# The orders of all engines written anew in a cross-attention and feed-forward kernel

**Trace summary.** One profiled execution on the slowest core, in us unless ns is written; L12 is line 12 of the kernel. 1 busy time (PEld: TensorE's weight loads), 2 busy tenths in 40 slices (PEclk: granted clock), 3 DMA queues, 4 the chain that ended last, 5 costly groups with the idle time before them and its releaser, 6 DMA issues.

```text
span 116.3 us, 1820 instructions; the slowest of 8 cores (113.1 to 116.3 us)
## 1 busy us (share of the span) xinstructions
PE 100.0 (86%) x726; PEld 78.0 (67%) x726; DVE 63.0 (54%) x107; ACT 44.0 (38%) x58; POOL 47.7 (41%) x35
## 2 busy tenths in 40 slices
PE   4930799959999999999995189999996999999991
PEld 4920799958998987698863053776665888464460
DVE  1306859898004530686289437596382578756031
ACT  4302367708544468996930527008001003021000
POOL 4001000570998567999599999700000010100000
PEclk9999558999999999999999855999999999999999
DMA  3789999998987744568400990000000000010222
GB/s 94 162 252 298 276 315 361 330 265 290 259 217 203 206 149 168 180 194 211 147 0 12 376 339 0 0 0 0 0 0 6 0 0 0 0 58 32 90 96 90
DMA packets 5944, 16.51 MB, mean 142 GB/s; under 512 B 560, under 2 KB 1072, under 8 KB 5936
## 3 DMA queue, kind: packets, MB, share of 16 engines
...
...
## 4 chain that ended last, share of the span: by engine, by line
PE 70%; DVE 12%; DMA 7%; ACT 4%; issue 2%; SPq 1%; POOL 1%; ACTq 0%
PE s_all L731 11%; PE bank_a L633 10%; PE bank_b L633 10%; PE bank_b L700 10%; PE bank_a L700 8%; DMA raw<-kvx 7%; PE bank_y L681 5%; PE s_all L651 5%; PE bank_d L684 3%; DVE xn L443 3%; DVE kvx_s L263 2%; PE s_all L667 2%; PE s_all L597 1%; ACT kvx_s L342 1%; DVE xt L449 1%
## 5 line engine op out<-in xcount | busy, mean ns | idle before, releaser
L263 POOL TENSOR_TENSOR wq_s<-raw,wq_s 128x1024 fp32r<-128x1024 f32 x8 | 19.1, 2399 | 6.8 <-ACT wq_s L342 6.8
L313 POOL TENSOR_TENSOR rstd<-ve,minus_half 128x1 f32<-128x1 f32 x4 | 2.9, 719 | 44.8 <-DVE ve L433 44.8
L263 POOL TENSOR_TENSOR wo_s<-raw,wo_s 128x1024 fp32r<-128x1024 f32 x8 | 18.9, 2385 | 0.0
L464 DVE TRANSPOSE_TENSOR_REDUCE block_max<-s_all 128x32 f32<-128x1024 f32 x8 | 9.6, 1229 | 14.1 <-PE s_all L651 14.1
L700 PE MATMUL bank_a<-wo_s,y_s 128*128 128x512 f32 x48 | 12.6, 400 | 1.4 <-DVE y_s L511 1.4
L597 PE MATMUL s_all<-kvx_s 128*128 128x256 f32 x48 | 8.7, 325 | 5.4 <-DVE kvx_s L263 5.4
L731 PE MATMUL s_all<-ffn_s,xnt 128*128 128x512 f16 (+1 forms) x64 | 13.3, 366 | 0.0
L633 PE MATMUL bank_a<-xt,wq_s 128*128 128x256 f32 x96 | 12.9, 287 | 0.1
L633 PE MATMUL bank_b<-xt,wq_s 128*128 128x256 f32 x96 | 12.7, 287 | 0.0
L633 PEld LDWEIGHTS bank_b<-xt,wq_s 128*128 128x128 f32 x96 | 11.9, 191 | 1.0 <-issue 1.0
L633 PEld LDWEIGHTS bank_a<-xt,wq_s 128*128 128x128 f32 x96 | 11.9, 191 | 0.9 <-issue 0.6
...
## 6 DMA issues: line engine op xcount, KB each, us to landing
...
```

What stands on the lines that cost most here:

```text
L263: engine.tensor_tensor(raw_part(i, LO), raw_whole(i), raw_part(i, HI).bitcast(F32), ALU.subtract).then_inc(done, 1)
L464: dve.tensor_reduce(block_max[:, 2 * h:2 * h + 2, HI, :], s_all[:, 2 * h:2 * h + 2, :].rearrange("p u (c s) -> p u c s", s=HD), AX, ALU.ma ...
```

**Timings so far.**

- median of 3 runs: 117.17 us (116.94 to 117.49)
- the profiled execution: 118.1 us, span of its slowest core (6) 116.3 us
- spans of the 8 cores: 113.1 to 116.3 us
- busy in the span: TensorE, VectorE, GpSimd, ScalarE: 100.0, 63.0, 47.7, 44.0 us
- bytes moved: 16.51 MB, mean 142 GB/s
- start of TensorE's work: 18 idle transposes 1.53 to 4.91 us, K/V chunk 0 to 7.0 us
- landing of the constants: 8.6 us behind their issue at 19.01 us
- pieces on TensorE at full clock, from the chain of waits: K/V chunk 1.44, `add_max` 0.44, `attend` pair (both halves) 1.94, `project` part of 12 matmuls 2.72, four transposes 0.44 us
- `attend` pair of unit 2, at the reduced clock: 69.39 to 72.94 us

**Computes.**

```python
Q = layernorm(x) @ Wq + bq          # 32 heads of 32, 16 x 128 tokens, 1024 wide
K = ctx @ Wk + bk; V = ctx @ Wv + bv  # 8 heads of 32
w = softmax(Q K^T / sqrt(32))       # 4 query heads share a K/V head
x = x + (w V) @ Wo + bo
x = x + scale * (ei(layernorm(x)) @ kernel)   # last 205 columns times -4
```

**Modification.** All five tables are written anew; no function changes. The work is the same, with two additions: two more idle transposes at the start (20 for 18), and 16 idle transposes between K/V chunks 0 and 1. GpSimd makes the low parts of K/V chunks 1, 3, 4, 6 and 7 (raw 2, 4, 5, 7, 8), which VectorE made, and VectorE makes that of raw 24, which GpSimd made. The first x is loaded behind raw 2 instead of ahead of it, the second ahead of raw 6 instead of behind it, the constants one place later. In the attention the pieces are cut and placed differently.

```diff
-N_WARM = 18
+N_WARM = 20
...
 LOADS = (
-    ("raw", 0), ("raw", 1), ("x", 0), ("raw", 2), ("raw", 3), ("raw", 4), ("raw", 5), ("raw", 6), ("x", 1),
-    ("raw", 7), ("raw", 8), ("raw", 9), ("raw", 10), ("raw", 11), ("raw", 12), ("const", 0), ("raw", 13),
+    ("raw", 0), ("raw", 1), ("raw", 2), ("x", 0), ("raw", 3), ("raw", 4), ("raw", 5), ("x", 1), ("raw", 6),
+    ("raw", 7), ("raw", 8), ("raw", 9), ("raw", 10), ("raw", 11), ("raw", 12), ("raw", 13), ("const", 0),
...
 POOL_STEPS = (
-    ("inv_std", 0), ("inv_std", 1), ("split_lo", 9), ("split_lo", 10), ("split_lo", 11), ("split_lo", 12),
...
+    ("split_lo", 2), ("inv_std", 0), ("split_lo", 4), ("split_lo", 5), ("inv_std", 1), ("split_lo", 7),
...
 DVE_STEPS = (
...
+    ("split_lo", 0), ("split_lo", 1), ("x_stats", 0), ("split_lo", 3), ("x_norm", 0), ("make_masks",),
+    ("x_stats", 1), ("split_lo", 6), ("x_norm", 1), ("xt_out", 0, 0), ("xt_out", 0, 1), ("xt_out", 1, 0),
...
+    ("inverse", 2), ("y_norm", 2), ("spread_max", 3), ("x2_add", 1), ("y_lo", 2), ("split_lo", 24),
...
 PE_STEPS = (
-    ("kv_chunk", 0), ("kv_chunk", 1), ("transpose_x", 0, 0), ("transpose_x", 0, 1), ("kv_chunk", 2),
...
+    ("kv_chunk", 0), ("keep_warm", 16), ("kv_chunk", 1), ("kv_chunk", 2),
...
```

More of the change, by code:

```diff
@@ L76 @@
[L76 to L84, removed]
+    ("split_hi", 0), ("split_hi", 1), ("split_hi", 2), ("split_hi", 3), ("split_hi", 4), ("split_hi", 5),
+    ("xt_out", 0, 0), ("split_hi", 6), ("split_hi", 7), ("xt_out", 0, 1), ("split_hi", 8), ("split_hi", 9),
@@ new lines @@
+    ("xt_out", 1, 0), ("split_hi", 10), ("xt_out", 1, 1), ("split_hi", 11), ("k_out", 0), ("k_out", 1),
+    ("split_hi", 12), ("q_out", 0), ("q_out", 1), ("split_hi", 13), ("split_hi", 14), ("q_out", 2),
+    ("exps", 0, 0), ("exps", 0, 1), ("q_out", 3), ("split_hi", 15), ("q_out", 4), ("split_hi", 16),
+    ("split_hi", 17), ("split_hi", 18), ("q_out", 5), ("y_out", 0), ("exps", 1, 0), ("exps", 1, 1),
+    ("q_out", 6), ("split_hi", 19), ("split_hi", 20), ("q_out", 7), ("exps", 2, 0), ("exps", 2, 1),
@@ L85 @@
+    ("y_out", 1), ("split_hi", 21), ("split_hi", 22), ("split_hi", 23), ("y_out", 2), ("split_hi", 24),
+    ("exps", 3, 0), ("exps", 3, 1), ("scale_ffn",), ("y_out", 3), ("x2t_out", 0, 0), ("x2t_out", 0, 1),
+    ("x2t_out", 1, 0), ("x2t_out", 1, 1),
 )
 DVE_STEPS = (
-    ("make_masks",), ("split_lo", 0), ("split_lo", 1), ("x_stats", 0), ("split_lo", 2), ("x_norm", 0),
-    ("split_lo", 3), ("split_lo", 4), ("xt_out", 0, 0), ("split_lo", 5), ("xt_out", 0, 1), ("split_lo", 6),
-    ("x_stats", 1), ("split_lo", 7), ("x_norm", 1), ("split_lo", 8), ("xt_out", 1, 0), ("xt_out", 1, 1),
@@ L99 @@
-    ("ffn_out", 0, 0), ("x2t_out", 1, 0), ("x2t_out", 1, 1), ("ffn_out", 0, 1), ("ffn_out", 1, 0),
-    ("ffn_out", 1, 1), ("ffn_out", 1, 2),
+    ("split_lo", 0), ("split_lo", 1), ("x_stats", 0), ("split_lo", 3), ("x_norm", 0), ("make_masks",),
+    ("x_stats", 1), ("split_lo", 6), ("x_norm", 1), ("xt_out", 0, 0), ("xt_out", 0, 1), ("xt_out", 1, 0),
+    ("xt_out", 1, 1), ("v_out", 0), ("v_out", 1), ("key_max", 0, 0), ("key_max", 0, 1), ("spread_max", 0),
+    ("totals", 0), ("inverse", 0), ("key_max", 1, 0), ("key_max", 1, 1), ("y_norm", 0), ("spread_max", 1),
@@ L101 @@
+    ("y_lo", 0), ("key_max", 2, 0), ("key_max", 2, 1), ("totals", 1), ("spread_max", 2), ("inverse", 1),
+    ("y_norm", 1), ("y_lo", 1), ("key_max", 3, 0), ("key_max", 3, 1), ("totals", 2), ("x2_add", 0),
+    ("inverse", 2), ("y_norm", 2), ("spread_max", 3), ("x2_add", 1), ("y_lo", 2), ("split_lo", 24),
+    ("x2_add", 2), ("totals", 3), ("inverse", 3), ("y_norm", 3), ("y_lo", 3), ("x2_add", 3), ("x2_add", 4),
[3 rows of a table added]
+    ("ffn_out", 0, 1), ("ffn_out", 1, 0), ("ffn_out", 1, 1), ("ffn_out", 1, 2),
 )
@@ L103 @@
 PE_STEPS = (
-    ("kv_chunk", 0), ("kv_chunk", 1), ("transpose_x", 0, 0), ("transpose_x", 0, 1), ("kv_chunk", 2),
[L105 to L117, removed]
+    ("kv_chunk", 0), ("keep_warm", 16), ("kv_chunk", 1), ("kv_chunk", 2),
+    ("transpose_x", 0, 0), ("transpose_x", 0, 1), ("kv_chunk", 3), ("kv_chunk", 4), ("kv_chunk", 5),
@@ new lines @@
+    ("transpose_x", 1, 0), ("transpose_x", 1, 1), ("kv_chunk", 6), ("kv_chunk", 7), ("q_head", 0, 0, 8),
+    ("q_head", 1, 0, 8), ("q_head", 2, 0, 2), ("scores", 0), ("q_head", 2, 2, 8), ("q_head", 3, 0, 2),
+    ("turn_max", 0), ("q_head", 3, 2, 7), ("add_max", 0), ("q_head", 3, 7, 8), ("q_head", 4, 0, 3),
+    ("attend", 0, 0), ("attend", 0, 1), ("q_head", 4, 3, 4), ("scores", 1), ("q_head", 4, 4, 8),
+    ("q_head", 5, 0, 6), ("turn_max", 1), ("q_head", 5, 6, 8), ("q_head", 6, 0, 3), ("add_max", 1),
@@ new lines @@
+    ("q_head", 6, 3, 8), ("q_head", 7, 0, 1), ("scores", 2), ("q_head", 7, 1, 3), ("attend", 1, 0),
+    ("attend", 1, 1), ("q_head", 7, 3, 4), ("project", 0, 0, 1), ("turn_max", 2), ("q_head", 7, 4, 8),
+    ("add_max", 2), ("project", 0, 1, 2), ("scores", 3), ("attend", 2, 0), ("project", 0, 2, 3),
+    ("attend", 2, 1), ("project", 0, 3, 4), ("project", 1, 0, 3), ("turn_max", 3), ("project", 1, 3, 4),
+    ("project", 2, 0, 2), ("add_max", 3), ("project", 2, 2, 4), ("attend", 3, 0), ("attend", 3, 1),
```

17 lines of the change are left out of this document (9 added, 8 removed), and 6 rows, old and new, of the table DVE_STEPS.

**Outcome.** The edit saved 6.2% of the run time.

The changed kernel took 110.12 us (median of 4 runs, 109.22 to 110.28) against 117.18 us before; the ratio is 0.938, with a 95% interval of 0.932 to 0.944. 111.0 us was forecast, in a range of 109.4 to 114.0. All ratios in this document leave out executions that were slow as a whole or in which cores 0 to 3 or 4 to 7 were together held at a lower clock, so that `e5_x_first` rests on one execution of seven, `e7_unfill_unit2` on two of six and the repeated changed kernel on three of six. The profiled execution took 110.26 us, its slowest core's span is 108.5 us.

The account below looks back on a forecast made before the run. TensorE was taken as the bound, 100.0 us busy in 116.3. Gains of 1.5 (start) and 5.5 (attention) made 7.0 us off the profiled 118.1, so 111.1; 111.0 us was predicted, range 109.4 to 114.0 over the rivals.

Parts of the forecast that it names:

- The two-part sum: Whole kernel: 1.5 us from the start and 5.5 from the attention, 7.0 us off the profiled execution.
- The attention's term: From `q_head` 0 to `project`: 5.4 us of waits and 2.6 of half clock go, 2.0 and 0.5 come: 5.5 us.
- the start's term: Up to `q_head` 0 on core 6: it starts at 27.15 us in place of 28.67, a gain of 1.5 us.
- Raw 7 lands at 19.66 as before: Loads at the start: raw 7 lands at an unchanged time, from which GpSimd's chain to `q_head` 0 was computed.
- The half clock of K/V chunks 1 to 2 costs nothing: Start, TensorE: the lower clock there adds no time, since the supply sets the pace.
- The meeting of the engines: Start, `x_norm` 1 against GpSimd's raw 7: whoever is first excludes the other; VectorE taken as first by 0.2 us.
- GpSimd is first: Start, alternative branch: `x_norm` 1 ends at 23.1 us and `q_head` 0 starts at 27.9, a gain of 0.8 us.
- Giving GpSimd half of the low parts: Start: mutual exclusion speaks against this split, but decides only between `q_head` 0 at 27.15 and 27.9 us.
- The waits of unit 2: Attention, TensorE: 0.15 us left for `mx`, 1.3 for `exps` 2, and 0.25 for `y_lo` 1.
- The clock in unit 3: Attention: full clock taken, 2.6 us gained; the rival that it falls again gave 113.6 us, chance 0.14.
- a clock of 0.50 past 60 us: Attention: named in advance as one of the observations that would show the forecast wrong.
- The correction from 7.0 to 6.2 us: Whole kernel: a median run likely has less half clock to win back, so 111.0 us, not 7.0 off 117.17.

Follow-up runs that it names:

- e5_x_first: The changed kernel with the old load order (first x ahead of raw 2, second behind raw 6, constants ahead of raw 13): ratio 0.964 to the kernel before.
- e7_unfill_unit2: The changed kernel with half of `q_head` 7 put ahead of `turn_max` 2, so nothing stands between `turn_max` 2 and `add_max` 2: ratio 0.967 to the kernel before.
- e9_x1_late: The changed kernel with only the second x loaded behind raw 6 again: ratio 0.963 to the kernel before.
- e3_no_idle: The changed kernel without the 16 idle transposes between K/V chunks 0 and 1: ratio 0.940 to the kernel before.
- e8_x0_first: The changed kernel with only the first x loaded ahead of raw 2 again: ratio 0.953 to the kernel before.

**Why the prediction was right, and where it was not.**

The direction and the range held, and 111.0 is 0.9 us above the measured 110.1. Some luck is in the sum, 7.0 us against 7.1 measured: it had 0.8 too little for the start and 0.5 too much for the attention.

- *The two-part sum*, 1.5 and 5.5 us. Shown: parts of 2.3 and 5.0 us that add. The attention's term holds within 0.5. From `q_head` 0 to the end I had 109.3 - 27.15 = 82.1 us for core 6; it took 81.7.
- *The step that missed is the start's term*, "a gain of 1.5 us" with `q_head` 0 at 27.15: 2.3 us were measured for the start alone (1.5 to 3.1, so the forecast lies at the edge), and `q_head` 0 began at 25.58 on core 6, and 2.4 us earlier than before in the mean of the cores. The way of the chain on core 6 was as forecast, from raw 7 through GpSimd to the first low part of Wq. The root of the miss is "Raw 7 lands at 19.66 as before": on core 6 it was there at 18.5 us. That is 1.2 of the 1.6 us. The 19.66 was no fixed point either, as in the same trace of before raw 7 had landed by 17.35 us on core 0. The other 0.4 us: GpSimd began it at 19.43, 0.1 behind its high part, where I had it wait 0.65 for the norm.
- *The second x.* I had counted its earlier landing as nothing but the start of the norm. `e9_x1_late` shows 2.9 us for it: a late norm, kept out by GpSimd on seven cores, and the clock lost behind it on the slowest.
- *A slip in the working* that changes nothing: raw 2 has the 512 KB of the x less ahead of it, not 384; the sum uses the right numbers.
- *"The half clock of K/V chunks 1 to 2 costs nothing"* and the supply alone sets the pace: wrong as a rule. `e3_no_idle` has the fallen clock at no cost that can be told, but `e8_x0_first` loses 1.8 us by a late chunk 1, through ScalarE's `xt_out` ahead of the high part of raw 6 and the norm that is late behind it. I had followed the GpSimd chain and not ScalarE's queue.
- *The meeting of the engines.* On core 7 the rows of the branch "GpSimd is first" came: `x_norm` 2.39 us, the transposes waited 1.2. On six cores VectorE was first, as taken. But the branch was priced 0.75 us above the other, and cores 3 and 7 began `q_head` 0 at 25.4, no later than the rest.
- *Giving GpSimd half of the low parts.* I weighed it as a risk; the runs show neither gain nor loss from it as such (0.938 and 0.941, to some 0.8%).
- *The waits of unit 2.* 0.15 and 1.3 us were forecast, 0.2 and 1.2 measured; 0 for the last `y_lo`, and none was there. The 0.25 for `y_lo` 1 did not show.
- *The clock in unit 3.* I took it as full and gave its fall a chance of 0.14 and a price of 2.6 us. It fell there on one core of the profiled run, which was the slowest. So one of the signs that I had named for being wrong came, "a clock of 0.50 past 60 us", though on one core only. The price was 1.4 us and not 2.6, since the clock was back at 65.1 us, in the middle of `attend` 2. My 2.6 came from core 6 of the trace before, where it stayed down to some 73 us; on core 0 of that trace it was back at 69. The rival was right as a mechanism for single cores. Since the slowest core counts, it is likely to be in the median too, but only the profiled execution shows where a clock fell.
- *The correction from 7.0 to 6.2 us* for a run at the median was not borne out: 7.1 us were gained. The larger start stands against the slightly smaller attention and this correction.
